# Routed experts' slots: counted batch by batch inside the attention, the tile order fetched by one indirect transfer, shared and routed experts in one block

## The diff under test

A table of choices with room for every expert's own region is filled batch by batch: the plan of pieces gets a new kind, `count`, and VectorE gets `mark` (which choices go to which expert, and a running count by expert) and `place` (each choice's place in its expert's region). GpSimd scatters the first three batches' token numbers inside the attention, two transfers behind each cut of probabilities. The last batch's eight follow in the experts' stage. There VectorE works out which row of the table each tile is, one indirect transfer fetches the 38 rows, TensorE turns them, and the shared and the routed experts stand in one block with no barrier between them.

```diff
+    table = nc.dram_tensor("choice_slots", (TABLE_ROWS * P, 1), I32).ap()
 # the plan of pieces, jobs_of(i)
-            return outs(b - 1) + gates(1, 0) + h[:4] + gates(1, 1) + h[4:] + downs(1)
+            return outs(b - 1) + gates(1, 0) + h[:4] + gates(1, 1) + h[4:] + downs(1) + [("count", b - 1)]
...
         if not ahead:
-            return gates(0, 1) if k == 2 else downs(0)
-        return features(b + 1, 0) + values(b + 1) if k == 2 else features(b + 1, 1)
+            return [("count", b - 1)] + gates(0, 1) if k == 2 else downs(0)
+        return ([("count", b - 1)] if b else []) + features(b + 1, 0) + values(b + 1) if k == 2 else features(b + 1, 1)
 # GpSimd in the attention
+        def scatter_choice(c):
+            if c == 0:
+                pool.wait_ge(filled, 16)
+                pool.wait_ge(places_in, 16 * 4)
+            if c % 8 == 0:
+                pool.wait_ge(address_ready, c // 8 + 1)
+            pool.indirect_dma_start(table, bass.IndirectOffsetOnAxis(ap=address_all[:, c:c + 1], axis=0),
+                                    myself[:, c // TOP_K:c // TOP_K + 1], None).then_inc(scattered, 16)
...
                         cut(i, s // 2)
+                        for c in waiting[:2]:
+                            scatter_choice(c)
+                        waiting = waiting[2:]
+                    for kind, b in done(i, at, 3, "count"):
+                        if b < B - 1:
+                            waiting += range(8 * b, 8 * b + 8)
...
+        pool.wait_ge(scattered, 16 * 8 * (B - 1))
 # TensorE in the attention
+            elif kind == "count":
+                pe.wait_ge(choice_ready, n + 1)
+                if n == 0:
+                    pe.wait_ge(places_in, 16 * 4)
+                nc.tensor.matmul(bank[:, 0:8 * R], before_less[:], onehot[:].rearrange("p e j -> p (e j)"), start=True, stop=False)
+                last = nc.tensor.matmul(bank[:, 0:8 * R], ones_f[:], incl[:].rearrange("p e j -> p (e j)"), start=False, stop=True)
+                if n == B - 1:
+                    last = nc.tensor.matmul(bank[:, 8 * R:9 * R], ones_f[:], incl[:, :, 7], start=True, stop=True)
+                last.then_inc(counted, 1)
 # VectorE in the attention
+        def mark(b):
+
+            if b == 0:
+                dve.wait_ge(presets, 3)
+                dve.wait_ge(places_in, 16 * 4)
+            else:
+                dve.wait_ge(count_kept, b)
+            steps.after(nc.vector.tensor_tensor(
+                onehot[:], count_up[:, 0:R].unsqueeze(2).to_broadcast([P, R, 8]),
+                at_all[:, 4 * b:4 * b + 4, :].rearrange("p t k -> p (t k)").unsqueeze(1).to_broadcast([P, R, 8]), ALU.is_equal))
+            steps.after(nc.vector.tensor_copy(carry, onehot[:]))
+            if b:
+                steps.after(nc.vector.tensor_tensor(carry[:, :, 0], carry[:, :, 0], incl[:, :, 7], ALU.add))
+            for e in range(R):
+                last = nc.vector.tensor_tensor_scan(incl[:, e, :], ones_f[:, 0:8], carry[:, e, :], 0.0, ALU.mult, ALU.add)
+            last.then_inc(choice_ready, 1)
+
+        def place(b):
+            dve.wait_ge(counted, b + 1)
+            now = slice(8 * b, 8 * b + 8)
+            if b == B - 1:
+                nc.vector.tensor_copy(totals[:], bank_of("count", b)[:, 8 * R:9 * R])
+            nc.vector.tensor_tensor(chosen.rearrange("p e j -> p (e j)"), onehot[:].rearrange("p e j -> p (e j)"),
+                                    bank_of("count", b)[:, 0:8 * R], ALU.mult).then_inc(count_kept, 1)
+            dve.wait_ge(count_kept, b + 1)
+            steps.after(nc.vector.tensor_reduce(place_all[:, now], chosen.rearrange("p e j -> p j e"), AX_X, ALU.add))
+            steps.after(nc.vector.scalar_tensor_tensor(out=chosen[:, 0, :], in0=at_all[:, 4 * b:4 * b + 4, :].rearrange("p t k -> p (t k)"),
+                                                       scalar=float(TOKENS), in1=place_all[:, now], op0=ALU.mult, op1=ALU.add))
+            nc.vector.tensor_copy(address_all[:, now], chosen[:, 0, :]).then_inc(address_ready, 1)
+            dve.wait_ge(address_ready, b + 1)
...
                             choose(n)
+                            mark(n)
+                    for kind, n in done(i, at, 1, "count"):
+                        place(n)
...
-        for at in (0, 1):
-            for kind, n in done(LAST + 1, at, 2, "turn_z"):
-                choose(n)
+        place(B - 1)
 # the experts' stage: GpSimd, then TensorE
-            for c in range(T):
-                pool.indirect_dma_start(table, bass.IndirectOffsetOnAxis(ap=address[:, c:c + 1], axis=0),
+            for c in range(T - 2 * GROUP, T):
+                pool.indirect_dma_start(table, bass.IndirectOffsetOnAxis(ap=address_all[:, c:c + 1], axis=0),
                                         myself[:, c // TOP_K:c // TOP_K + 1], None).then_inc(scattered, 16)
+            pool.wait_ge(scattered, 16 * 2 * GROUP)
+            pool.wait_ge(row_ready, 1)
+            pool.indirect_dma_start(whoT[:], None, table.rearrange("(r p) o -> r (p o)", p=P),
+                                    bass.IndirectOffsetOnAxis(ap=row_at[0:TILES_G, 0:1], axis=0)).then_inc(gathered_who, 16)
+            pool.wait_ge(who_ready, 1)
...
+            shared_gates(0)
+            shared_gates(1)
+            pe.wait_ge(whoT_ready, 1)
+            nc.tensor.transpose(ps[:, 6, 0:TILES_G], whoT_f[:], ident[0:TILES_G, 0:TILES_G]).then_inc(who_turned, 1)
+            shared_down_of(0)
+            shared_down_of(1)
+
+            pe.wait_ge(added, 2 * GROUP)
+            pe.wait_ge(who_ready, 1)
+            pe.wait_ge(w_in, 16 * 3 * R)
+
```

More of the change, by code:

```diff
@@ L2116 @@
 TILES_G = TOP_K * TILES + N_EXPERTS - 2
+TABLE_ROWS = (N_EXPERTS - 1) * TILES + TILES_G
 ROWS = 32
@@ L2130, in latent_layer @@
         ident, ln2, spare = sb("ident", [P, P]), sb("ln2", [P, KD]), sb("spare", [P, 2 * KD * S])
-        before, ones, myself, count_up = sb("before", [P, P]), sb("ones", [P, P]), sb("myself", [P, TILES], I32), sb("count_up", [P, TILES_G])
-        places = before, ones, myself, count_up
+        before_less, ones, myself, count_up = sb("before_less", [P, P]), sb("ones", [P, P]), sb("myself", [P, TILES], I32), sb("count_up", [P, TILES_G])
+        places = before_less, ones, myself, count_up
+        place_all, address_all = sb("place_all", [P, TOP_K * TILES]), sb("address_all", [P, TOP_K * TILES], I32)
+        totals = sb("totals", [P, N_EXPERTS - 1])
+        choices = place_all, address_all, totals
+        table = nc.dram_tensor("choice_slots", (TABLE_ROWS * P, 1), I32).ap()
         shared_gate, shared_up = (spare[:, j * KD * F_LAT:(j + 1) * KD * F_LAT].rearrange("p (k f) -> p k f", k=KD) for j in (0, 1))
@@ L2167, in load_constants @@
                     sp.dma_start(t[:], d[n]).then_inc(choice_in, 16)
-                for t, n in zip(places, ("before", "ones", "myself", "count_up")):
+                for t, n in zip(places, ("before_less", "ones", "myself", "count_up")):
                     sp.dma_start(t[:], d[n][:, 0:TILES_G] if n == "count_up" else d[n]).then_inc(places_in, 16)
@@ L2174, in latent_layer, with latent_attention @@
             arrivals = ident_in, ln1_in, low_in, rope_in, features_in, v_in, mask_in, wo_in, choice_in, places_in
-            latent_attention(nc, d, weights, arrivals, inner, acc, hT, at_all, share_all, ident, ln2, spare, shared, places, normed)
+            latent_attention(nc, d, weights, arrivals, inner, acc, hT, at_all, share_all, ident, ln2, spare, shared, places, choices, table, normed)
         nc.all_engine_barrier()
-        latent_experts(nc, d, ctx, acc, hT, at_all, share_all, ident, ln2, shared, places, normed, out)
-def latent_attention(nc, d, weights, arrivals, ctx, acc, hT, at_all, share_all, ident, ln2, spare, shared, places, normed):
+        latent_experts(nc, d, ctx, acc, hT, at_all, share_all, ident, ln2, shared, places, choices, table, normed, out)
+def latent_attention(nc, d, weights, arrivals, ctx, acc, hT, at_all, share_all, ident, ln2, spare, shared, places, choices, table, normed):
     CHUNKS = B * GROUP
@@ L2240, in pieces_of @@
         return KD if kind in ("low", "out", "logits", "gate", "up") or (kind == "rope" and n % 2) else 1
-    COST = {"turn_x": 0.44, "turn_h": 0.44, "turn_z": 0.3}
-    LAST_AT = {"out": 0, "gate": 4, "up": 4, "turn_h": 5, "logits": 7, "turn_z": 8, "down": 8}
+    COST = {"turn_x": 0.44, "turn_h": 0.44, "turn_z": 0.3, "count": 0.4}
+    LAST_AT = {"out": 0, "gate": 4, "up": 4, "turn_h": 5, "logits": 7, "turn_z": 8, "down": 8, "count": 11}
     pieces_at, done_at, order = {}, {}, []
@@ L2302, in latent_attention @@
     last_q, last_k = ([sb(f"{n}{j}", [P, 2, S]) for j in (0, 1)] for n in ("last_q", "last_k"))
-    v, ones32 = [sb(f"v{j}", [P, 4, D]) for j in (0, 1)], sb("ones32", [P, ROWS])
+    v = [sb(f"v{j}", [P, 4, D]) for j in (0, 1)]
     neg_max = [sb(f"neg_max{j}", [P, GROUP, 4]) for j in (0, 1)]
@@ L2314, in latent_attention @@
```

(122 more changed lines are left out.)

126 lines of the change are left out of this document (23 added, 103 removed).

## What the kernel has to compute

```python
def moe(x, sh_gate, sh_up, sh_down, r_gate, r_up, r_down, router_w, router_b):
    shared = expert_ffn(x, sh_gate, sh_up, sh_down)
    logits = x @ router_w + router_b
    probs = jax.nn.sigmoid(logits)
    scores, idx = jax.lax.top_k(probs, TOPK)            # TOPK = 2 of 7
    scores = scores / jnp.sum(scores, axis=-1, keepdims=True)
    w = jnp.sum(jax.nn.one_hot(idx, NR, dtype=x.dtype) * scores[..., None], axis=-2)
    combined = jnp.zeros_like(x)
    for e in range(NR):
        combined = combined + w[..., e:e + 1] * expert_ffn(x, r_gate[e], r_up[e], r_down[e])
    return shared + combined
h = x + attention(rmsnorm(x, ln1_w), ...)
out = h + moe(rmsnorm(h, ln2_w), ...)
```

## The kernel as it stood

| what | value |
|---|---|
| median of 3 runs | 2669.42 us (2669.2 to 2670.39) |
| profiled execution, its own time | 2670.91 us |
| span of the profile | 2669.1 us |
| busy: TensorE (PE), VectorE (DVE), ScalarE (ACT), GpSimd (POOL) | 85%, 54%, 24%, 27% |
| granted TensorE clock, mean | 0.926 |
| attention, 2060 to 2130 us: PE and DVE busy, clock | 63.21 us, 38.62 us, 0.93 |
| attention, 2130 to 2200 us: PE and DVE busy, clock | 61.96 us, 42.58 us, 0.95 |
| end of the attention, 2265 to 2321 us: PE busy, clock | 44.18 us, 0.91 |
| shared experts, 2321 to 2341 us: PE busy, clock | 18.50 us, 0.83 |
| turn to the routed experts, 2375 to 2400 us: PE busy, clock | 19.24 us, 0.78 |
| routed experts, 2400 to 2600 us: PE busy, clock | 200.00 us, 1.00 |

### One profiled run, no edit

How to read it: one execution, slowest core, us unless ns; L and a number is a source line. 1 busy time by engine, 2 the same in 40 slices (tenths; PEclk the granted TensorE clock), 3 DMA queues, 4 the chain that set the end, 5 groups by cost and what they waited for, 6 DMA issues and landing times. The chain is left out here.

```text
span 2669.1 us, 29687 instructions
## 1 busy us (share of the span) xinstructions
PE 2276.7 (85%) x10068; PEld 1041.9 (39%) x10069; DVE 1429.5 (54%) x3193; ACT 643.8 (24%) x1119; POOL 721.8 (27%) x1034
## 2 busy tenths in 40 slices
PE   8999994996999999858999997358898888879990
PEld 3343341454544444324444443123333333334540
DVE  5987945443722213836676774755666564422226
ACT  2221220222012221123434333223322322002222
POOL 2110000231731112733333333621111111151215
PEclk9999996997999999978999999678999999889995
DMA  7012020116116775654334330300000000242226
GB/s 257 0 55 87 8 102 33 47 66 237 33 27 249 252 258 191 184 149 101 79 78 89 82 72 1 103 0 2 1 17 2 17 25 17 67 144 92 87 82 197
DMA packets 101458, 239.72 MB, mean 90 GB/s; under 512 B 18237, under 2 KB 42349, under 8 KB 94158
## 3 DMA queue, kind: packets, MB, share of 16 engines
q1 hardware_dynamic: 76654, 176.69, 21.3%
q0 software_dynamic: 20064, 52.93, 6.5%
q10 hardware_dynamic: 4608, 8.39, 0.8%
HBM read 187.46 MB, written 50.70 MB: 89 GB/s over the span
## 5 line engine op out<-in xcount | busy, mean ns | idle before, releaser
L1836 DVE CUSTOM_DVE_ANT_0 D_ps<-D_ps,D_mask 128x256 f32<-128x256 f32 (+1 forms) x512 | 186.5, 419 | 68.3 <-PE D_ps L1732 67.3
L1584 POOL TENSOR_SCALAR_AFFINE_SELECT D_probs<-D_probs 128x256 f32<-128x256 f32 x256 | 106.1, 420 | 286.6 <-ACT D_probs L1642 286.3
L1642 ACT ACTIVATE D_probs<-D_ps 128x512 f32<-128x512 f32 (+1 forms) x256 | 125.3, 543 | 161.5 <-PE D_ps L1754 161.3
L2752 DVE TENSOR_REDUCE F_neg_max<-F_ps 128x4 f32<-128x2048 f32 (+1 forms) x64 | 94.0, 1489 | 113.5 <-PE F_ps L2648 104.7
L3165 PE MATMUL G_ps<-G_gate_up,G_xgT 128*128 x304 | 138.8, 600 | 0.0
L2511 ACT ACTIVATE F_probs<-F_ps 128x1536 f32<-128x1536 f32 (+1 forms) x48 | 76.4, 1592 | 197.1 <-PE F_ps L2664 197.1
L331 PE MATMUL A_ps<-A_wo,A_h 128*128 128x512 f32 x160 | 88.9, 708 | 35.3 <-DVE A_h L500 35.3
L1128 PE MATMUL C_ps<-C_down_shared,C_hs 128*128 128x512 f32 x256 | 115.4, 601 | 2.4 <-DVE rows L1298 2.4
L1116 PE MATMUL C_ps<-C_xT,C_gate_shared 128*128 128x512 f32 x256 | 115.4, 594 | 0.5 <-ACT C_xT L991 0.5
L1116 PE MATMUL C_ps<-C_xT,C_up_shared 128*128 128x512 f32 x256 | 115.1, 593 | 0.0
L2414 POOL TENSOR_SCALAR_AFFINE_SELECT F_probs<-F_probs 128x512 f32<-128x512 f32 x64 | 41.5, 659 | 224.3 <-ACT F_probs L2511 224.3
(11 more groups left out here) (437 smaller groups left out, 4612.3 us busy)
## 6 DMA issues: line engine op xcount, KB each, us to landing
C_ring<-moe_experts_dram SPq DMA_DIRECT2D x32, 1536.0 KB, 7.3
qk_parts<-D_parts SPq DMA_DIRECT2D x32, 384.0 KB, 2.5
choice_rows<-G_y SPq DMA_DIRECT2D x38, 256.0 KB, 2.0
B_w<-ctx_dram SPq DMA_DIRECT2D x8, 1024.0 KB, 9.1
slot_rows<-C_y ACTq DMA_DIRECT2D x32, 256.0 KB, 7.4
D_q_stack<-qk_parts SPq DMA_DIRECT2D x16, 384.0 KB, 4.8
D_k_stack<-qk_parts SPq DMA_DIRECT2D x16, 384.0 KB, 7.7
A_xT<-xT_dram SPq DMA_DIRECT2D x4, 1024.0 KB, 8.2
```

Source lines behind the costliest of these rows:

```text
L1584: last = nc.gpsimd.affine_select(now[:, :, 0:P], now[:, :, 0:P], [[0, 2], [1, P]], ALU.is_ge, 0.0, base=0, channel_multiplier=-1)
L1642: nc.scalar.activation(probs[at % 2][:, 2 * pair:2 * pair + 2, 0:w], ps[:, 4 + unit % 3, :].rearrange("p (h q) -> p h q", h=2)[:, :, 0:w], ...
L1836: last = nc.vector.tensor_tensor_reduce(now, now, mask[:, first:256], 1.0, -3e38, ALU.add, ALU.max, maxima[n % 2][:, head, t:t + 1])
L2752: last = nc.vector.tensor_reduce(neg_max[n % 2][:, :, t], ps[:, 0:GROUP, at:at + w], AX_X, ALU.max, negate=True)
```

## Expected

The prediction took TensorE, in order, to set the pace where the change acts, VectorE close behind. Terms summed to +21.5 - 16 = +5.5 us, a lower clock perhaps adding one or two: 2676 us, range 2663 to 2686.

## On the chip

Slower: a run takes 0.96% more time than it did.

The changed kernel takes 2691.23 us (median of 10 runs, 2687.08 to 2694.28), the kernel before 2667.39 us beside it (10 runs). One more execution of the changed kernel, which is not in the median, took 2679.14 us. The ratio is 1.0096, interval 1.0081 to 1.011. The prediction said slower, but 2676 us with a range to 2686.

The account below looks back on a forecast made before the run.

Parts of the forecast that it names:

- TensorE waits at the count: Attention: the count waits in TensorE's queue for choice and marking; 7 us each at three batches, less slack, +18 us.
- the clock: A lower TensorE clock behind three idle stretches of 8 us may add one or two us.
- slack that the later chunks would give back: Attention, three batches: slack gives back one us of the 7 us expected at each.
- The end of the attention and the start of the shared experts: Marking, count and placing behind the last batch's choice +3.5 us; shared products no longer wait for marking and counting, -2 us.
- The turn from the shared to the routed experts: Scatters, read back and barrier leave the path, -10.5 us; first tile's products and first transposes from a busy engine, -3.5 us.
- The idle gap of 11.60 us: TensorE's idle time between shared and routed experts goes; about 1 us wait for the last addition stays, so -10.5 us.
- the eight scatters and the one gather fit behind 43 us of shared experts: Experts' stage: the eight scatters and one gather left over fit behind 43 us of shared experts.

## Review

### Why the forecast had the right side and too small a loss

- **The main cause: TensorE waits at the count.** The change puts the count of a batch's choices at the head of TensorE's pieces right behind the turned logits, while VectorE still has its long reciprocal and the choice ahead of the marking. TensorE works in order, so it idled 6.97 us at the second batch and worked on only afterwards. The stretch from the first to the last turned logits grew from 323.0 to 347.1 us. With the count at the end of the same list of pieces, and everything else of the change kept, the kernel took 2671.15 us instead of 2691.23; with nothing but the wait put back at the old place it took 2690.06 us. So the wait costs about 19 of the 24 us by which the kernel became slower. The count's products, the marking, the placing and the scatters in the attention cost some 3 us there.
- **The forecast named this wait, with its mechanism right, but put 18 us on it where the stretch grew by 24.1, 20.6 of them from the wait alone.** It had idle time until the marking's end, the count, and 1.66 us of another wait given back: 7 us a batch. A little less was measured: 6.97 us idle and 0.87 us for the count, minus 1.66 us, is 6.2 us. Two terms failed, and both made the sum too small. It all but left out the clock: behind the idle time the next two groups of products took 2.03 and 2.99 us instead of 1.13 and 1.88, 2.0 us a batch, and the mean granted clock of 10 us behind the first wait was 0.72, where it had been 1.00. Only "one or two" us in all were allowed for that. And it took off 1 us a batch for slack that the later chunks would give back. In sum they gave back nothing: from the turned logits to the next scores behind the count the time grew by 8.4, 8.3 and 7.7 us, which is 24.3 us in all, and the whole stretch grew by 24.1 us. Between the second and the third batch's logits 2.1 us did come back, as some products there had run slowly in the kernel before (1.92 instead of 1.02 us); between the third and the last 1.7 us more were lost. The second batch's place alone is 8.2 us longer: 6.97 idle, 0.87 count, 0.39 from the filler product to the next scores. A smaller part of the stretch comes from the dense scatters: TensorE waited 3.5 us in all for the maxima's transfer; with the slots 152 bytes apart these waits are gone and the stretch is 2.9 us shorter.
- **The end of the attention and the start of the shared experts: +1.5 us, as forecast.** Marking, counting and placing behind the last batch's choice cost 3.5 us by the forecast and 3.9 us by the trace (last turned logits to the first operation behind the barrier, 15.86 us before and 19.76 us after); 2.4 us come back, as the shared products no longer wait for them.
- **The turn from the shared to the routed experts gave 6.8 us instead of 14.** The idle gap of 11.60 us went, as forecast, and the routed loop began at full clock: 3.70 us for its first products instead of 5.59. But the step that the eight scatters and the one gather fit behind 43 us of shared experts failed. The table was late: GpSimd waited 15.13 us for the last scatter to land, the gather of the table's rows took another 7.1 us, and TensorE idled 2.70 us and ran the down products at a lower clock (17.06 us instead of 13.90). Ahead of that, the gate and up products at the start of the stage took 0.9 us more (30.38 instead of 29.45).
- **The table was late because its words are adjacent.** The forecast took the scatters' cost from the kernel before, where neighbouring slots lie 152 bytes apart; the new table puts them 4 bytes apart. Holding back the weights left the scatters late (14.59 us), and moving the waits for the table only showed the weights to be late too (4.76 us). With the new kernel's slots 152 bytes apart the wait fell to 4.69 us and the kernel took 2681.18 us. With the old kernel's slots made adjacent that kernel's time rose from 2665.93 to 2687.11 us: the weights' transfers became slow, and the table's read stood behind them in SyncE's queue and came 11.5 us later. (Neither of these two kernels gives the right tokens to the right experts; the amount of work is the same.) Why the DMA engines are slow at this was not taken apart. The Trainium skill, "DMA: Bandwidth & Descriptors", section "Specifications", says that transfers below 512 bytes make the engine read, modify and write. Both tables are written in pieces of 4 bytes, so both fall under this rule, and between them the distance of the words made the difference. No run here has larger pieces.
- **What the profile had shown.** The wait at the count could be read from the rows before, and was. The layout of the table could be read from the diff, but no row before had a price for it.
- **Left open:** no run had the late count and the spread slots together, so whether both make the kernel faster than before was not tried. The two traces are 18.4 us apart and the medians 23.8 us; the other 5 us are not accounted for.

### What to carry to other kernels

Put a small piece that needs another engine's result where that result has long been there, and not at the first place where it is logically possible: on an engine that works in order, the whole queue waits, and then pays again at the lower clock. When a scatter's table gets a new layout, compare the distance of neighbouring words and not only the number of transfers; a price from the old layout does not carry over. And when a wait is moved away and the time stays, look for a second transfer that is late for the same reason.

### What the runs showed of the hardware that was not expected

- Scatters of 4-byte words to adjacent addresses slowed the traffic beside them: over two stretches of 10 us, beside the same scatters' issue rate (one in 1.27 us), what the DMA engines moved, mostly weights, fell from 241 and 234 GB/s to 145 and 78 GB/s when only the distance of the words changed from 152 to 4 bytes. The DMA engines' busy share rose meanwhile, from 74% and 70% to 84% and 94%: a high busy share did not mean a high rate. An issue of weights on SyncE's queue took up to 8.68 us, where it had taken 2.3 us at most.
- Eight such scatters, issued over 8.9 us (2348.3 to 2357.2), took until 2373.27 us, 25 us in all, for 4 KB of data (8 times 128 words of 4 bytes). With the weights held back they took 24.5 us (2352.6 to 2377.1), with the slots 152 bytes apart 14.6 us (2350.8 to 2365.4).
- An idle time of 6.7 to 7 us on TensorE was followed by products at about half speed at all three batches, in the changed kernel and with the wait alone: 2.03 to 2.08 us instead of 1.13, and 2.99 to 3.62 us instead of 1.88, at the first two; 3.74 and 3.78 us instead of 1.98 at the third.
